# A tower of a recommender on one core: products by the gram per tile on half of TensorE's rows, in two banks, ahead of the channels' products

## The chip, the cores and the metric

The kernel runs on one core of a Trainium2 chip. The metric is the device time of one execution in microseconds (us). Engines: TensorE (PE; its weight loads are shown apart as PEld), VectorE (DVE), ScalarE (ACT), GpSimd (POOL) and SyncE (SP), each with its own queue that runs in order and waits on semaphores.

## What is computed

For 512 samples, 26 embedding rows each of 64 numbers are gathered. The reference, cut to what matters:

```python
def layer_norm(x, g, b):
    m = jnp.mean(x, axis=-1, keepdims=True)
    v = jnp.mean(jnp.square(x - m), axis=-1, keepdims=True)
    return (x - m) * jax.lax.rsqrt(v + EPS) * g + b

e = jnp.stack([tbl_i[ids[:, i]] for i in range(26)], axis=1)
x = layer_norm(dense_t @ Wd.T, gd, bd)
y = layer_norm(jnp.einsum('bnd,ed->bne', e, Ws), gs, bs)
y = layer_norm(jnp.einsum('bne,pn->bep', y, Wsi), gsi, bsi)
T = jnp.concatenate([x[:, None, :], jnp.swapaxes(y, 1, 2)], axis=1)
Z = jnp.einsum('bnd,bmd->bnm', T, T)
z = layer_norm(Z[:, TRIL_I, TRIL_J] @ Wl.T, gl, bl)[..., :384]
h = jnp.concatenate([z, dense_t], axis=1)
h = jnp.maximum(h @ W_top1 + b_top1, 0.0)
h = jnp.maximum(h @ W_top2 + b_top2, 0.0)
out = h @ W_top3
```

## The kernel before

**Tiles, windows, slots.** The samples go in 8 chunks of 64. A chunk is 13 tiles of 128 gathered rows (`TILES`), cut into 4 windows of 16 samples; `GROUP` gives a window's tiles: 4, 4, 2 and 3. So there are N = 32 windows. One loop over slots, `for n in range(SLOTS)` with SLOTS = N + 6, is written out for each of TensorE, VectorE and ScalarE. In slot n window n is transposed, window n-2 is mixed, n-3 goes to channels and n-4 gets its products. GpSimd gathers one tile after another, each by an indirect DMA (L307), with no wait on other engines; only one tile of chunk 4 comes row by row over SyncE's queue.

**A window's way.** `turn_rows` (L848) waits for the window's gathers and transposes its tiles in pairs into bank 0 (`etp`); ScalarE copies them (`copy_turned`, L657). `by_gram` (L861) multiplies a pair by the gram matrix of the embedding's weights: `gram` has it twice on the diagonal of a 128 x 128 matrix, so one product of 128 rows serves both tiles; a lone tile of a group of three takes the right half only. The result `qp` also lies in bank 0. VectorE multiplies it by the rows (`rows_by_gram`, L417) and sums (`variance`), ScalarE takes the root, VectorE inverts it and scales the rows (`scale_rows`, L435). `mix_rows` (L872) mixes the 26 rows of each sample into bank 1 (`up`), on tiles of 128 rows by 64 columns; ScalarE copies it (`copy_u`). `to_channels` (L892) multiplies by the weights in two halves of 64 rows, each into its own bank of the pair `vp`. ScalarE squares, VectorE sums, and `scale_channels` (L451) writes T. `products` (L916) makes T times T per sample.

**Blocks.** Every 8 windows (128 samples, block k) the products are turned into features (`turn_first`, `turn_second` on VectorE, `turn_tiles` and `turn_five` on TensorE), go through `out_products` (three parts of four matmuls of 512 columns, L957) and `out_five`, a layer norm, `turn_out`, `first_layer` (L1019), `second_layer` and `third_layer`. `block_at(n, d)` gives the block whose step stands d slots behind its 8th window's products; with it all block work is put into slots by hand. The last block has its own functions behind the loop.

**What sets the order.** Nothing but the order in which the calls stand in the slots' loops and the semaphores. `turn_rows(m)` waits on `qe_done` for VectorE's reading of the last window's `qp`, as both lie in bank 0; `mix_rows(m)` waits on `es_ok` for its scaled rows and on `u_copied`. The dense input's products use bank 1 (`x_bank`) before the mixing does. `keep_clock` fills waits at the end with matmuls whose result isn't used.

Of the kernel before, what the change touches and what calls it, by code (L numbers as in the profile page):

```python
# [90 lines left out]
def tower(nc, tables, ids, lone_ids, consts, hot, wst, wsi_rows, gs, bs, pair_shifts, wlt,  # L91
          dense_t, wdt, gd, bd, gl, bl, w1, b1, w2, b2, w3, out):
    ctx = ExitStack()
    with ctx:  # L94
# [96 lines left out]
        x_bank = ps[:, 1, :]  # L191
# [121 lines left out]
        def _(dve):  # L313
# [218 lines left out]
            for n in range(SLOTS):  # L532
                k = block_at(n, 3)
                if k is not None:
                    turn_second(k)
# [3 lines left out]
                k = block_at(n, 9, LAST - 1)  # L539
                if k is not None:  # L540
                    add_dense(k)
                if 0 <= n - WLM_SLOT < NQ:
                    low_weights(n - WLM_SLOT)
                if n == N + 3:
                    scale_out(LAST - 1)
                if n == N + 2:
                    moments_of_out(LAST - 1)
                k = block_at(n, 7, LAST - 1)
                if k is not None:
                    scale_out(k)  # L550
                if n == N - 1:
                    low_features(LAST - 1)
                if 0 <= n - 1 < N:
                    rows_by_gram(n - 1)
                if 0 <= n - 4 < N:
                    invert_channels(n - 4)
                if n == 0:
                    pair_coefficients(0)
                if 0 <= n - 1 < N:
                    variance(n - 1)  # L560
                if 0 <= n - 4 < N:
                    scale_channels(n - 4)
                if 0 <= n - 1 < N:
                    invert_rows(n - 1)
                if n == 1:
                    pair_coefficients(1)
                if 0 <= n - 3 < N:
                    squares_of_channels(n - 3)
# [4 lines left out]
                if k is not None:  # L573
                    turn_first(k, 0)
                if 0 <= n - 1 < N:
                    scale_rows(n - 1)
                if n == 3:
                    clear_turned()
                k = block_at(n, 1)
                if k is not None:  # L580
                    turn_first(k, 1)
# [20 lines left out]
        def _(act):  # L602
# [137 lines left out]
            for n in range(SLOTS):  # L740
                if 0 <= n - 4 < N:
                    std_of_channels(n - 4)
                k = block_at(n, 9, LAST - 1)
                if k is not None:
                    relu_first(k)
# [6 lines left out]
                if n == 0:  # L752
                    affine_x()
                k = block_at(n, 6, LAST - 1)
                if k is not None:
                    std_of_out(k)
                if 0 <= n - 3 < N:
                    square_channels(n - 3)
                if n == W5_SLOT + NT:
                    act.wait_ge(p_w5, 1)  # L760
                    nc.scalar.activation(wl5[:, :], fp, ACT.Copy).then_inc(a_w5, 1)
                if 0 <= n - 1 < N:
                    std_of_rows(n - 1)
                if n == N + 2:
                    std_of_out(LAST - 1)
# [4 lines left out]
                if n % NW == NW - 1 and n < N:  # L770
                    put_x(n // NW)
                if 0 <= n - 2 < N:
                    seed(n - 2)
                k = block_at(n, 3)
                if k is not None:
                    copy_all_features(k)
                if n == N + 3:
                    affine(LAST - 1, 0)
                    affine(LAST - 1, 1)
                if n == 1:  # L780
                    copy_sums()
                k = block_at(n, 7, LAST - 1)
                if k is not None:
                    affine(k, 0)
                for i in range(1, len(HD) // 2):
# [8 lines left out]
                k = block_at(n, 9, LAST - 1)  # L794
                if k is not None:
                    relu_second(k)
                k = block_at(n, 7, LAST - 1)
                if k is not None:
                    affine(k, 1)
                k = block_at(n, 7, LAST - 1)  # L800
# [23 lines left out]
        def _(pe):  # L824
# [8 lines left out]
            for bank in range(2, 6):  # L833
                last = nc.tensor.matmul(ps[:, bank, 0:HP], ones_1[:, :], ones_1[:, :].unsqueeze(1).broadcast_to([P, 2, P]),
                                        start=True, stop=True)
            last.then_inc(bits_ok, 1)
# [24 lines left out]
            def by_gram(m):  # L861
                w = m % NW
                pe.wait_ge(et_c, m + 1)
                if m == 0:
                    pe.wait_ge(a_gram, 2)
                for i, (t, new) in enumerate(pairs(w)):
                    lone, at = new - t, new - GROUP[w][0]
                    last = nc.tensor.matmul(qp[:, at:at + 2 - lone, :], et[:, m % 2, i, :], gram[:, D * lone:],  # L868
                                            start=True, stop=True)
                last.then_inc(q_done, 1)  # L870

            def mix_rows(m):  # L872
# [402 lines left out]
```

## Time and profile before

| what | us |
|---|---|
| median of 3 runs | 168.81 |
| lowest and highest run | 168.36, 170.68 |
| the profiled execution, device time | 168.31 |
| its span, first to last instruction | 166.5 |
| TensorE busy in the span | 152.7 |
| GpSimd busy in the span | 98.3 |

A row of a view of groups gives line, engine, operation, what is written and read, shapes, count, busy time and mean duration of one in ns, then idle time before the group and who ended it. Matmuls are pipelined, so their ends are modelled and records overlap. A PE row `64*128` uses 64 rows and 128 columns of the array. The chain of work that ended last is followed back from the last instruction, at each step to what released it.

### The profile page before, as it was taken

The numbers are of one execution on the slowest core, as the hardware profiler recorded it, in microseconds if no ns is written. First come the engines' busy times: TensorE is split into PE (matmuls) and PEld (weight loads), VectorE is DVE, ScalarE is ACT, GpSimd is POOL, SyncE is SP. The second block draws the span as 40 slices with busy tenths as digits, with TensorE's granted clock in tenths as the row PEclk, the third lists the DMA queues.
The fourth block names the chain that finished last, engine by engine and source line by source line (L and its number), as shares of the span: only waits on it lengthen the run. The fifth ranks groups of instructions, "written<-read, shape, count | busy, mean of one in ns | idle before, by whom it ended". The sixth has DMA issues, their size and how long they took to land.

```text
span 166.5 us, 5662 instructions
## 1 busy us (share of the span) xinstructions
PE 152.7 (92%) x2155; PEld 118.0 (71%) x2155; DVE 112.4 (68%) x319; ACT 100.1 (60%) x292; POOL 98.3 (59%) x107
## 2 busy tenths in 40 slices
PE   7398798898888997999999999999999899989994
PEld 6184454565567776877789888767998777779883
DVE  3627562657878979956975898569488766985520
ACT  3201335677878786765796689558767766653221
POOL 3777777777777777777777777777777600000000
PEclk9956999999999999999999999999999999999999
DMA  5831137111742111111111111111111100000000
GB/s 126 290 98 26 26 68 308 25 32 33 203 167 31 29 24 37 29 24 34 25 28 29 34 28 24 31 28 28 32 28 24 35 0 4 2 6 4 0 0 0
DMA packets 6609, 8.32 MB, mean 50 GB/s; under 512 B 3395, under 2 KB 4293, under 8 KB 6454
## 3 DMA queue, kind: packets, MB, share of 16 engines
q0 software_dynamic: 3296, 3.38, 10.3%
q1 hardware_dynamic: 2998, 4.41, 8.4%
q8 instruction: 17, 0.28, 0.7%
q10 hardware_dynamic: 288, 0.17, 0.4%
q14 instruction: 10, 0.08, 0.1%
HBM read 7.95 MB, written 0.00 MB: 48 GB/s over the span
## 4 chain that ended last, share of the span: by engine, by line
POOL 56%; issue 18%; PE 17%; DMA 3%; DVE 1%; ACT 1%; POOLq 1%
POOL emb L307 56%; DMA emb<-in_tables,idx 2%; PE ps L957 2%; PE ps L1019 2%; PE ps L1029 2%; PE ps L979 2%; PE ps L886 1%; PE ps L900 1%; PE ps L1039 1%; DMA ids_sb<-in_ids 1%; PE ps L1047 1%; PE ps L926 1%; PE ps L1008 1%; POOLq L94 1%; PE ps L1056 1%
## 5 line engine op out<-in xcount | busy, mean ns | idle before, releaser
L307 POOL DMA_INDIRECT emb<-in_tables,idx x103 | 98.1, 952 | 33.7 <-issue 31.1
L673 ACT ACTIVATE vsq<-ps 128x512 f32<-128x512 f32 x32 | 19.2, 599 | 14.3 <-PE ps L900 13.9
L886 PE MATMUL ps<-mix,es 128*64 128x64 f32 (+5 forms) x320 | 25.3, 280 | 0.0
L886 PEld LDWEIGHTS ps<-mix,es 128*64 128x64 f32 x320 | 19.9, 136 | 5.3 <-DVE es L435 0.8
L868 PE MATMUL ps<-gram,et 128*128 128x128 f32 (+1 forms) x112 | 20.6, 300 | 3.1 <-ACT et L657 2.7
L900 PE MATMUL ps<-u,wg 64*128 64x128 f32 x256 | 22.9, 297 | 0.2
L900 PEld LDWEIGHTS ps<-u,wg 64*128 64x128 f32 x256 | 16.8, 186 | 7.5 <-issue 5.0
L451 DVE TENSOR_TENSOR T<-ps,r 128x512 f32<-128x512 f32 x32 | 21.8, 680 | 0.1
L441 DVE TENSOR_REDUCE ss<-vsq 128x16 f32<-128x512 f32 x32 | 21.1, 659 | 0.0
L632 ACT ACTIVATE ps<-shift 128x512 f32<-128x512 f32 x32 | 19.2, 600 | 0.0
L868 PEld LDWEIGHTS ps<-gram,et 128*128 128x128 f32 x112 | 14.9, 190 | 5.5 <-ACT et L657 4.5
L926 PEld LDWEIGHTS ps<-T 128*32 128x32 f32 x1024 | 12.2, 110 | 9.3 <-issue 8.7
L417 DVE TENSOR_TENSOR qe<-ps,emb 128x256 f32<-128x256 f32 (+2 forms) x32 | 11.7, 366 | 10.5 <-PE ps L868 10.4
L685 ACT ACTIVATE zs<-ps 128x136 f32<-128x136 f32 x32 | 9.1, 283 | 13.9 <-PE ps L926 13.8
L926 PE MATMUL ps<-T 128*32 128x34 f32 x1024 | 15.2, 198 | 2.2 <-issue 2.2
L857 PE MATMUL ps<-const_sb,emb 128*128 128x128 f32 x56 | 12.9, 300 | 0.8 <-DMA emb<-in_tables,idx 0.5
L657 ACT ACTIVATE et<-ps 128x256 f32<-128x256 f32 x32 | 12.2, 381 | 2.4 <-PE ps L857 2.4
L667 ACT ACTIVATE u<-ps 128x256 f32<-128x256 f32 x32 | 12.0, 376 | 0.1
L435 DVE TENSOR_TENSOR es<-emb,rstd 128x256 f32<-128x256 f32 (+2 forms) x32 | 11.5, 361 | 0.0
L429 DVE RECIPROCAL rstd<-std 128x4 f32<-128x4 f32 (+2 forms) x32 | 5.4, 169 | 7.7 <-ACT std L662 6.8
L423 DVE TENSOR_REDUCE var<-qe 128x4 f32<-128x256 f32 (+2 forms) x32 | 10.5, 329 | 0.1
L662 ACT ACTIVATE std<-var,eps 128x4 f32<-128x4 f32 (+2 forms) x32 | 9.3, 291 | 1.2 <-DVE var L423 1.1
(137 smaller groups left out, 220.0 us busy)
## 6 DMA issues: line engine op xcount, KB each, us to landing
emb<-in_tables SPq DMA_DIRECT2D x128, 0.2 KB
emb<-in_tables,idx POOLq DMA_INDIRECT x103, 2.4
wl_sb<-in_wlt SPq DMA_DIRECT2D x1, 1280.0 KB, 6.4
w_sb<-in_w SPq DMA_DIRECT2D x2, 512.0 KB, 4.8
w_sb<-in_w SPq DMA_DIRECT2D x1, 768.0 KB
dn<-in_dense_t SPq DMA_DIRECT2D x1, 512.0 KB, 3.8
wsi_sb<-in_wsi_rows SPq DMA_DIRECT2D x1, 208.0 KB, 3.3
hot_sb<-in_hot SPq DMA_DIRECT2D x1, 160.0 KB
```

What stands on the lines that cost most here:

```text
L307: nc.gpsimd.indirect_dma_start(emb[:, c, t, :], None, tables, bass.IndirectOffsetOnAxis(ap=idx[:, at:at + 1], axis=0),).then_inc(gath[c][w ...
L441: nc.vector.tensor_reduce(ss[:, m % 2, :], vsq[:, m % 2, :].rearrange("p (s q) -> p s q", s=WIN), AX.X, ALU.add).then_inc(ss_ok, 1)
L451: nc.vector.tensor_tensor(T[:, c % 2, WIN * w:WIN * (w + 1), 2:C].rearrange("p (h s) q -> p h s q", h=2), vp[m % 2].rearrange("p h (s q) - ...
L632: nc.scalar.activation(vp[m % 2].rearrange("p h (s q) -> p h s q", s=HALF), shift[:, :].unsqueeze(1).unsqueeze(1).broadcast_to([P, 2, HALF ...
L657: nc.scalar.activation(et[:, m % 2, :, :], etp, ACT.Copy).then_inc(et_c, 1)
L667: nc.scalar.activation(u[:, m % 2, :], up, ACT.Copy).then_inc(u_copied, 1)
L673: nc.scalar.activation(vsq[:, m % 2, :].rearrange("p (h c) -> p h c", h=2), vp[m % 2], ACT.Square).then_inc(sq_ok, 1)
L857: last = nc.tensor.transpose(etp[:, i, :], emb[:, c, t:t + 2, :].rearrange("p t d -> p (t d)"), ident)
L868: last = nc.tensor.matmul(qp[:, at:at + 2 - lone, :], et[:, m % 2, i, :], gram[:, D * lone:], start=True, stop=True)
L886: last = nc.tensor.matmul(up[D * h:D * h + D, PROJ * s0:PROJ * (s0 + ns)], es[:, c % 2, t, :], mix[:, t, at:at + ns, :].rearrange("p b q - ...
L900: last = nc.tensor.matmul(vp[m % 2][:, h, at:at + HP // 2], wg[rows, :], u[rows, m % 2, at:at + HP // 2], start=False, stop=(at > 0), skip ...
L926: last = nc.tensor.matmul(gp[32 * j:32 * j + 32, C * g:C * (g + 1)], T[:, c % 2, s, 2:C], T[:, c % 2, s, :], start=True, stop=True)
```

## The change

Each tile of a pair gets its own product by the gram, on rows 0 to 63 or 64 to 127 of the array, and the two halves write to bank 0 and bank 1. So `rows_by_gram` reads two banks, and needs a second instruction for a group's odd tile. `mix_rows`, which writes bank 1, waits for that read, and `by_gram` for the copy of bank 1. The dense input's products move to bank 3, which a later `set_bits` prepares for the channels. In TensorE's loop `by_gram` comes last in a slot and `to_channels` first in the next, as before, but what stood at the slot's end and start between them (`hidden_dense`, `shift_weights`) is moved away. All three loops are reordered.

```diff
-        qp = ps[:, 0, 2 * P:2 * P + 4 * D].rearrange("p (t d) -> p t d", d=D)
+        qp = ps[:, 0:2, 2 * P:2 * P + 2 * D].rearrange("p b (i d) -> p i b d", d=D)
-        x_bank = ps[:, 1, :]
+        x_bank = ps[:, 3, :]
@@ VectorE, rows_by_gram
-                nc.vector.tensor_tensor(qe[:, m % 2, 0:t1 - t0, :], qp[:, 0:t1 - t0, :], emb[:, c, t0:t1, :],
-                                        ALU.mult).then_inc(qe_done, 1)
+                two = (t1 - t0) // 2 * 2
+                last = nc.vector.tensor_tensor(
+                    qe[:, m % 2, 0:two, :].rearrange("p (i b) d -> p i b d", b=2), qp[:, 0:two // 2, :, :],
+                    emb[:, c, t0:t0 + two, :].rearrange("p (i b) d -> p i b d", b=2), ALU.mult)
+                if two < t1 - t0:
+                    last = nc.vector.tensor_tensor(qe[:, m % 2, two, :], qp[:, two // 2, 1, :], emb[:, c, t0 + two, :],
+                                                   ALU.mult)
+                last.then_inc(qe_done, 1)
@@ ScalarE, seed
-                    act.wait_ge(bits_ok, 1)
+                    act.wait_ge(bits_ok, 2)
@@ TensorE, by_gram
+                if m >= 2:
+                    pe.wait_ge(u_copied, m - 1)
                 for i, (t, new) in enumerate(pairs(w)):
-                    lone, at = new - t, new - GROUP[w][0]
-                    last = nc.tensor.matmul(qp[:, at:at + 2 - lone, :], et[:, m % 2, i, :], gram[:, D * lone:],
-                                            start=True, stop=True)
+                    for h in range(new - t, 2):
+                        half = slice(D * h, D * h + D)
+                        last = nc.tensor.matmul(qp[:, i, h, :], et[half, m % 2, i, :], gram[half, half],
+                                                start=True, stop=True)
@@ TensorE, mix_rows
-                if m == 0:
-                    pe.wait_ge(a_s, 1)
+                pe.wait_ge(qe_done, min(m + 2, N))
```

The loops' new order, as far as it differs:

```
TensorE, slot n:   set_bits([3]) if n == 2; to_channels(n-3); out_products(2, 1) if n == 32; mix_rows(n-2);
                   turn_rows(n); out_products(k, 2) [d=5]; hidden_dense; keep_clock(4) if n == 34;
                   second_layer(k, 0) [d=9]; turn_out(k) [d=7]; first_layer(2, 0), (2, 1) if n == 37;
                   out_five(2) if n == 33; turn_tiles(k, 1) [d=3]; out_products(k, 0) [d=4];
                   out_products(2, 0) if n == 31; first_layer(k, 0), (k, 1) [d=8];
                   keep_clock(1) twice and turn_out(2) if n == 35; out_five(k) [d=5]; out_products(k, 1) [d=4];
                   out_products(2, 2) if n == 32; second_layer(k, 1) [d=9]; sums_of_x if n == 1;
                   first_layer(k, 2), (k, 3) [d=8]; turn_x if n == 0; products(n-4); shift_weights;
                   by_gram(n); turn_tiles(k, 0) [d=2, before 3]
before:            shift_weights; to_channels; mix_rows; ...; first_layer(k, 0), (k, 1) [d=8]; turn_rows; ...;
                   products(n-4); by_gram(n); keep_clock(1) and turn_out(2) if n == 34; hidden_dense
VectorE:           rows_by_gram stands ahead of scale_out(k), low_features(k) and turn_second(k) (before: behind
                   them); turn_second at d=2 (before 3); squares_of_channels ahead of invert_rows
ScalarE:           std_of_out(k) at d=7 (before 6), relu_second at d=10 (before 9), put_x behind the seed,
                   affine_x behind the first copies, copy_sums first in slot 1
```

## Rows read from the trace of the kernel before

**Rows 1.** The page's first part: busy time, share of the span, instructions per engine.
```profile
PE 152.7 (92%) x2155; PEld 118.0 (71%) x2155; DVE 112.4 (68%) x319; ACT 100.1 (60%) x292; POOL 98.3 (59%) x107
```

**Rows 2.** The page's chain that ended last, as shares of the span.
```profile
POOL 56%; issue 18%; PE 17%; DMA 3%; DVE 1%; ACT 1%; POOLq 1%
```

**Rows 3.** The gathers' line, 107 to 134: ns min/median/max, first and last start.
```profile
L307 POOL DMA_INDIRECT emb<-in_tables,idx x21: 940/944/966, 106.3 to 131.2; - x21
...
DMA to landing us min/median/max: 2.4/2.4/3.9
```

**Rows 4.** The tile emb, 131 to 134.5: the last gather.
```profile
DMA to landing us min/median/max: 2.4/2.4/2.4
```

**Rows 5.** The tile emb, 114.9 to 115.5: the last gather of slot 27.
```profile
L307 POOL DMA_INDIRECT emb<-in_tables,idx x1: 947/947/947, 115.0 to 115.0; - x1
...
DMA to landing us min/median/max: 3.9/3.9/3.9
```

**Rows 6.** The view of waits: total us, times, longest.
```profile
PEld ps L857 <- DMA emb<-in_tables,idx: 0.7, 1, 0.7
```

**Rows 7.** The chain in order of time: start, us to the next step, what.
```profile
127.48 3.74 DMA emb<-in_tables,idx
...
131.27 0.33 PE ps L857
131.60 0.47 PE ps L938 x4
...
134.55 0.37 PE ps L857 x2
134.92 1.87 PE ps L957 x8
...
137.18 0.59 PE ps L868 x4
137.77 0.65 PE ps L900 x8
```

**Rows 8.** Groups of instructions by line, shapes kept apart.
```profile
L886 PEld LDWEIGHTS ps<-mix,es 128*64 128x64 f32 x320 | 19.9, 136 | 5.3 <-DVE es L435 0.8
...
L868 PEld LDWEIGHTS ps<-gram,et 128*128 128x128 f32 x112 | 14.9, 190 | 5.5 <-ACT et L657 4.5
...
L417 DVE TENSOR_TENSOR qe<-ps,emb 128x256 f32<-128x256 f32 x16 | 6.6, 410 | 2.5 <-PE ps L868 2.5
L417 DVE TENSOR_TENSOR qe<-ps,emb 128x192 f32<-128x192 f32 x8 | 2.8, 356 | 7.4 <-PE ps L868 7.4
...
L417 DVE TENSOR_TENSOR qe<-ps,emb 128x128 f32<-128x128 f32 x8 | 2.3, 286 | 0.6 <-PE ps L868 0.5
```

**Rows 9.** The timeline of slots 28 and 29: start, us, engine, line.
```profile
125.53 0.71 PE L868 MATMUL ps<-gram,et 128*128 128x128 f32 x4
...
126.17 0.52 PEld L900 LDWEIGHTS ps<-u,wg 64*128 64x128 f32 x8
...
126.28 0.42 DVE L417 TENSOR_TENSOR qe<-ps,emb 128x256 f32<-128x256 f32 x1 [0.48 <-PE ps L868]
...
126.82 0.77 PE L886 MATMUL ps<-mix,es 128*64 128x64 f32 x10
```

**Rows 10.** The timeline of slot 18: VectorE's read of q and the mixing.
```profile
82.53 0.42 DVE L417 TENSOR_TENSOR qe<-ps,emb 128x256 f32<-128x256 f32 x1
82.71 0.64 PEld L886 LDWEIGHTS ps<-mix,es 128*64 128x64 f32 x10
```

**Rows 11.** The timeline of slot 27: first layer, then the transposes.
```profile
117.55 1.42 PEld L1019 LDWEIGHTS ps<-zn,w_sb 128*128 128x128 f32 x12
...
118.88 0.25 PEld L857 LDWEIGHTS ps<-const_sb,emb 128*128 128x128 f32 x2
```

**Rows 12.** The page's third part, one DMA queue: packets, MB, share.
```profile
q8 instruction: 17, 0.28, 0.7%
```

**Rows 13.** The same queue between 116 and 118 us.
```profile
q8 instruction: 1, 0.02, 4.3%
```

More of the change, by code:

```diff
@@ L532, in _ @@
             for n in range(SLOTS):
-                k = block_at(n, 3)
-                if k is not None:
-                    turn_second(k)
+                if 0 <= n - WLM_SLOT < NQ:
+                    low_weights(n - WLM_SLOT)
+                if n == N + 2:
+                    moments_of_out(LAST - 1)
+                k = block_at(n, 9, LAST - 1)
+                if k is not None:
+                    add_dense(k)
+                if n == N + 3:
+                    scale_out(LAST - 1)
+                if 0 <= n - 1 < N:
+                    rows_by_gram(n - 1)
+                if n == N - 1:
+                    low_features(LAST - 1)
+                k = block_at(n, 7, LAST - 1)
+                if k is not None:
+                    scale_out(k)
                 k = block_at(n, 4, LAST - 1)
@@ L799, in _ @@
                     affine(k, 1)
+                if n % NW == NW - 1 and n < N:
+                    put_x(n // NW)
                 k = block_at(n, 7, LAST - 1)
@@ L832, in _, with set_bits @@
             pe.wait_ge(fill_ok, 1)
-            for bank in range(2, 6):
-                last = nc.tensor.matmul(ps[:, bank, 0:HP], ones_1[:, :], ones_1[:, :].unsqueeze(1).broadcast_to([P, 2, P]),
-                                        start=True, stop=True)
-            last.then_inc(bits_ok, 1)
+            def set_bits(banks):
+                for bank in banks:
+                    last = nc.tensor.matmul(ps[:, bank, 0:HP], ones_1[:, :],
+                                            ones_1[:, :].unsqueeze(1).broadcast_to([P, 2, P]), start=True, stop=True)
+                last.then_inc(bits_ok, 1)
+            set_bits(range(2, 6))
             pe.wait_ge(ld_const, 16)
@@ L1108, in _ @@
             for n in range(SLOTS):
-                if 0 <= n - W5_SLOT < NT:
-                    shift_weights(n - W5_SLOT)
+                if n == 2:
+                    pe.wait_ge(a_s, 1)
+                    set_bits([3])
                 if 0 <= n - 3 < N:
                     to_channels(n - 3)
+                if n == N + 0:
+                    out_products(LAST - 1, 1)
                 if 0 <= n - 2 < N:
                     mix_rows(n - 2)
+                if n < N:
+                    turn_rows(n)
+                k = block_at(n, 5, LAST - 1)
+                if k is not None:
+                    out_products(k, 2)
+                for at, slot in enumerate(HD):
+                    if n == slot:
+                        hidden_dense(at)
+                if n == N + 2:
+                    keep_clock(4)
+                k = block_at(n, 9, LAST - 1)
+                if k is not None:
+                    second_layer(k, 0)
+                k = block_at(n, 7, LAST - 1)
+                if k is not None:
+                    turn_out(k)
+                if n == N + 5:
+                    first_layer(LAST - 1, 0)
+                    first_layer(LAST - 1, 1)
                 if n == N + 1:
                     out_five(LAST - 1).then_inc(o_done, 1)
-                if n == 0:
-                    turn_x()
+                k = block_at(n, 3)
+                if k is not None:
+                    turn_tiles(k, 1)
+                k = block_at(n, 4, LAST - 1)
+                if k is not None:
+                    out_products(k, 0)
+                if n == N - 1:
+                    out_products(LAST - 1, 0)
                 k = block_at(n, 8, LAST - 1)
@@ L1177, in _ @@
                     products(n - 4)
+                if 0 <= n - W5_SLOT < NT:
+                    shift_weights(n - W5_SLOT)
                 if n < N:
                     by_gram(n)
-                if n == N + 2:
-                    keep_clock(1)
-                    turn_out(LAST - 1)
-                for at, slot in enumerate(HD):
-                    if n == slot:
-                        hidden_dense(at)
+                k = block_at(n, 2)
+                if k is not None:
+                    turn_tiles(k, 0)
             first_layer(LAST - 1, 2)
```

130 lines of the change are left out of this document (45 added, 85 removed).

## The prediction

> **What bounds the kernel now.** I first read the page's busy shares: TensorE works 92% of the span [rows 1]. That alone would make every tenth of a microsecond on TensorE count. The page's chain that ended last says otherwise: 56% of it are the gathers on GpSimd's queue and 18% the gaps between them [rows 2]. Both are true, and the view of the gathers shows how. From 106.3 to 131.2 us there are 21 of them, one each 1.25 us, each about 0.94 us long, and each lands a median of 2.4 us after its start [rows 3]. Nothing in the change touches their pace. The last one starts at 131.2 [rows 3] and lands after 2.4 us [rows 4], at about 133.6. The transposes that need it (`turn_rows(31)`) stand in the chain at 134.55 [rows 7]: 0.9 us later, because TensorE was still busy. One slot earlier it is the other way round: the chain goes from a gather that took 3.74 us to land straight to TensorE at 131.27 [rows 7], and TensorE's weight side had stood idle 0.7 us for it [rows 6]. So TensorE and the gathers run at the same pace; TensorE starts later and catches up just before the end. The consequence is lopsided: what TensorE saves before slot 31 can bring at most 0.9 us, what it loses beyond its slack comes out in full. Behind 134.55 TensorE is the bound for the next 9 us (products of out, channels, mixing, one behind the other [rows 7]), and after the loop a chain of dependent layers follows that the diff leaves alone.
>
> **The change part by part.**
>
> *The products by the gram.* In before a pair of tiles is one fp32 product, which the trace shows as two weight loads and two matmuls. The line has 112 loads in all [rows 8], for 7 products in each of 8 chunks. Four of these (two pairs) take 0.59 to 0.64 us until the channels' first load: 0.59 in the chain, where the group has a lone tile [rows 7], and 125.53 to about 126.17 for four tiles [rows 9]. Where does this time go? A load of 128 columns lasts 190 ns in the records and one of 64 columns 136 [rows 8]: 54 ns for 64 columns, about 0.11 us for 128. The four steps follow each other at that pace: 4 x 0.11 = 0.44. The rest, 0.2, is the change of tile mode: the last product runs out and the next mode's first load is exposed. The channels' products do the same: eight matmuls, two side by side, so four steps, in 0.65 [rows 7] = 0.44 + 0.2.
> After the change each tile is its own product on half the rows: 13 per chunk instead of 7, moving 64 columns instead of 128, the two halves into two banks. If halves run side by side as the channels' do, a pair is again two steps. Is a step shorter, as only 64 columns move? The stationary side still has 128 columns, and its load is 0.11. I take no gain from the columns but about 0.05 at the group's end, where no load follows. What does go is the change of mode to the channels: 0.2. Sum from the first load of the gram to the mixing: before 0.64 + 0.65 = 1.29; after 0.44 + 0.06 + 0.33 + 0.2 = 1.03. Saving without any wait: 0.26 us a slot.
> The Trainium skill (TensorE: Matmul & The Clock Gate, section "LDWEIGHTS") says that a load's time goes by its columns, P / 1.2 ns, and not by its rows: 107 ns here. By that rule, half the rows alone bring nothing; the trace's 0.11 agrees. Its page TensorEngine Tiling (Array Packing), section "Key Properties", has the drain at a change of mode, of which the 0.2 above is this trace's size.
>
> *The new wait.* `q` now uses bank 1, which the mixing writes. So `mix_rows` waits on `qe_done`, for VectorE's reading of the slot's `q`; before, only the later `turn_rows` waited for it. Behind it on TensorE's queue stand turn_rows, all block work and products; for those wait ScalarE's copies and, through them, VectorE. How late is it? At 125.53 the gram starts, its records end at 126.24, VectorE reads from 126.28 to 126.70, and the mixing starts at 126.82 [rows 9]. After the change VectorE would start 0.05 earlier and the mixing could go at about 126.70 (0.05 for the signal): 0.1 earlier and not 0.26. With two tiles the read is 0.13 shorter (286 against 410 ns [rows 8]): 0.2 saved. With three tiles the read becomes two instructions, 0.29 plus about 0.21 for 64 columns (by the step of 70 ns from 286 to 356 [rows 8]) against 0.36: it loses about 0.05. Over a chunk: 2 x 0.1 + 0.2 - 0.05 = 0.35 saved on TensorE, about 0.09 a slot.
> That holds where VectorE is free. In slot 18 it isn't: it reads at 82.53 to 82.95, and the mixing had started at 82.71 [rows 10]. There the new wait costs 0.3. For an estimate I allow for it in about one slot of three. Some of it is free, as the products of that slot wait for VectorE anyway; where it counts it takes back the gain of two or three slots. Bounds for the pace: 0.2 a slot gained, 0.15 lost; I take about 0.05 gained.
>
> *Moved work.* Half of the block's transposes (`turn_tiles(k, 0)`) goes to the slot before; four blocks take 0.47 [rows 7], so 0.2 leaves slot 30. It now stands between gram and channels, so there the mode saving is lost, three times. The first layer's first two parts (`first_layer(k, 0)` and `(k, 1)`) go from ahead of `turn_rows` to behind it. In slot 27 before, TensorE used its wait for the gathers to do them: 12 loads from 117.55 on, then the transposes at 118.88 [rows 11]. The gather they need started at 115.0 and landed after 3.9 us [rows 5], at 118.9. In the changed order this cover is gone: TensorE would stand from 117.5 to 118.9 and do 1.3 us of layers after. If the gather lands in the median 2.4, at 117.4, nothing is lost. So this move costs 0 or 1.3 there. `turn_second` a slot earlier lengthens VectorE's burst in three slots: 0 to 0.5 each, in the pace above. The second use of bank 3 at slot 2 (one more pair of fill matmuls) and the order of the first slots: -0.5 to +0.5, with room, as TensorE has all slots up to 27 to make it up.
>
> *The last slots.* `out_products(2, 1)` moves from slot 31 to slot 32, between channels and mixing. The eight matmuls took 1.87 [rows 7]; half is now later but still ahead of slots 33 to 35, so the sum is the same, plus 0.2 for one more change of mode, minus 0.2 for the gram of slot 31 that now joins the channels. Net 0.
>
> **Sum.** Behind `turn_rows(31)`: 0. Ahead of it: between -0.9 (landing of the last gather) and + what the pace loses. With a pace gain of 0.05 over slots 9 to 30, about 1 us, less 0.4 for the transposes' extra modes and 0.5 as an even share of the first layers' move, I get -0.1 to -0.3: I take -0.2. The profiled execution took 168.31 (span 166.5); it becomes 168.1. The median of the runs shown is 168.81, 0.5 above it; so 168.6.
>
> **Rivals.**
> *The first layers' cover is missed.* If slot 27's gather is late again, the products there come 1.2 later; 0.6 comes back in slot 30, where TensorE then no longer waits 0.6 for its late gather. +0.7 over the sum's zero: 169.5. For it: the late landing of 3.9 [rows 5]. Against it: in the 2 us of that gather's packets lies one packet of the instruction queue [rows 13], of 17 in the run [rows 12]. If those feed TensorE, 2 x 2155 instructions [rows 1] over 17 are 254 for one, and the change adds 2 x 96 before the end; the late landing would then move to another slot. Chance 0.2.
> *Slower: the read of q sets the pace.* If VectorE reads on average over 0.26 us later than the mixing could start, each slot is longer than before. At 0.4 late on average, 22 slots lose 0.14, that is 3.1, less 0.9 of slack and with 0.2 of slot 30's order: +2.4, 171.2. From 0.45 on it is over 2%. For it: slot 18 and the longer burst. Against it: VectorE works 68% [rows 1]. Chance 0.12.
> *The halves don't run side by side.* Then the gram has 26 steps a chunk instead of 14, and the read of q ends 12 x 0.11 = 1.3 later over a chunk. Less the 0.35 saved that is 0.97 lost; over the 5.5 chunks of slots 9 to 30 that makes 5.3, less 0.9 of slack: +4.4, 173.2. Against it: the channels' products in the same mode run two at a time. Chance 0.04.
> *Faster: TensorE waits for the gathers alone.* No cover missed, late reads all free: -0.9 before slot 31, and up to 0.5 from earlier reads behind it: 167.4 to 167.9. Chance 0.14.
> The rest, 0.5, is the sum's own case, 168.0 to 169.2.
>
> **Numbers.** Predicted 168.6. The range has to hold the fast case, the missed cover and half of the slower one: 167.4 to 170.8. A measurement of this kernel can tell about 2% from no change: 165.4 and 172.2. Faster 0.02 (nothing above reaches it, as the last landing stands at 133.6), slower 0.08 (the last third of the slower rival and the halves), same 0.90.
>
> **What would show it.** Gram and channels: the time from the first load of one to the mixing's first, 1.03 to 1.2 where it was 1.29; 208 loads on the gram's line. New idle of TensorE ahead of the mixing, released by VectorE's product. Transposes of slots 27, 30 and 31 at their gathers' landings: at 133.7 for slot 31 if TensorE keeps pace, beyond 134.6 if it doesn't. Last gather still at 131.2. The prediction is wrong if gathers start later, if the gram's group is longer than 0.5, or if the tail from the last transposes to the end, 32 us, changes by over 0.5.

## The result and the profile after

| what | before | after |
|---|---|---|
| median, us | 168.89 (168.36 to 170.68) | 172.66 (172.36 to 173.07) |
| ratio, 95% interval | | 1.026 (1.0225 to 1.0294) |
| profiled execution: device time, span | 168.31, 166.5 | 172.36, 170.6 |
| first transpose of slot 31 | 134.5 | 138.5 |

The kernel is 2.6% slower, outside the range forecast. The page after gives the busy shares [rows 1], the granted clock, and the chain's shares by engine [rows 2]:

```profile
PE 154.2 (90%) x2253; PEld 119.3 (70%) x2253; DVE 115.1 (67%) x327; ACT 100.4 (59%) x292; POOL 99.0 (58%) x107
...
PEclk9999985899999999999999999999999999999999
...
PE 69%; DVE 12%; ACT 12%; issue 4%; DMA 2%; SPq 1%; DVEq 0%; ACTq 0%
```

TensorE works only 1.5 us more than before and the span is 4.1 us longer. GpSimd, 56% of the chain before, is gone from it: TensorE no longer waits for any gather. The gathers themselves are little changed [rows 3]:

```profile
L308 POOL DMA_INDIRECT emb<-in_tables,idx x21: 940/944/1073, 106.8 to 131.9; - x21
...
DMA to landing us min/median/max: 2.3/2.4/3.5
```

The last one starts 0.7 us later and lands at about 134.3, but the transposes that need it start at 138.50. So the question is who made TensorE late, and where. The start of `turn_rows` in each slot serves as a ruler, and it is the same in every experiment. It gives this table (us later than in the kernel before, from the first weight load of the line in each slot):

```
kernel            slot 2    3      4      9      13     17     22     27     31
after             +1.17  +2.52  +1.60  +3.86  +3.84  +3.29  +4.34  +2.99  +4.02
sums_back         -1.00  -1.75  -2.66  -0.41  +0.23  +0.77  +1.83  +0.47  +1.57
order_sums        -1.84  -2.65  -3.56  -2.62  -0.85  +1.46  +2.76  +1.63  +3.01
order_only        -0.02  -0.82  -1.74  -0.96  +0.28  +0.18  +1.48  +0.35  +1.71
start_back        +0.80  +0.89  +1.04  +2.40  +2.40  +2.12  +3.20  +1.83  +2.87
fill              +3.19  +2.44  +1.53  +3.79  +3.79  +3.24  +4.31  +2.95  +3.98
fill_small        +1.17  +0.42  -0.49  +1.75  +1.75  +1.19  +2.25  +0.88  +1.92
gate_in_before    +0.08  +0.08  +0.08  +1.41  +2.14  +2.26  +2.59  +3.27  +3.34
gram_in_before    +0.88  +0.98  +1.12  +2.47  +3.13  +3.27  +3.54  +4.16  +4.24
q_first           +1.54  +1.62  +0.71  +2.60  +2.59  +2.05  +3.12  +1.77  +2.80
sums_q_first      -0.31  -1.06  -1.97  -0.07  -0.09  -0.01  +1.06  -0.30  +0.74
best              -1.28  -2.03  -2.94  -1.04  -0.42  -0.01  +0.92  +1.33  +1.09
```

The ruler has a trap where the diff moves work from one side of `turn_rows` to the other. In slots 4 to 8 the kernel before does one more `shift_weights` ahead of it, which holds TensorE about 0.9 us (gram to channels 1.50 us with it, 0.64 without). So the new order looks 0.9 better there than it is, in all rows but start_back, gate_in_before and gram_in_before, and slot 9 takes this back. Two parts of the first layer do the same in slot 27 (about 1 us; not in best), and `turn_tiles(k, 0)` makes the new order look about 0.4 worse in slot 22 (not in best). In slots 2, 3, 9, 13, 17 and 31 no moved work lies between.

Nearly all of the 4 us is there by slot 9: 2.5 by slot 3, 1.3 more by slot 9, and only 0.2 in the 22 slots behind. From slot 31 to the end the kernel takes 170.6 - 138.5 = 32.1 us, before 166.5 - 134.5 = 32.0.

**The start.** The timeline of slots 1 and 2 after (start, duration, engine, line, operation; in brackets the idle time before it and who ended it):

```profile
22.30 0.17 ACT L659 ACTIVATE sumx<-ps 128x4 f32<-128x4 f32 x1 [2.71 <-PE ps L1105]
22.37 0.29 ACT L669 ACTIVATE std<-var,eps 128x4 f32<-128x4 f32 x1
...
22.69 0.18 DVE L436 RECIPROCAL rstd<-std 128x4 f32<-128x4 f32 x1 [3.03 <-ACT std L669]
...
22.98 0.66 PE L881 MATMUL ps<-gram,et 64*128 64x64 f32 x8 [0.72 <-ACT et L664]
...
24.43 0.40 DVE L442 TENSOR_TENSOR es<-emb,rstd 128x256 f32<-128x256 f32 x1
24.77 0.40 DVE L419 TENSOR_TENSOR qe<-ps,emb 128x256 f32<-128x256 f32 x1
...
25.32 1.33 PE L899 MATMUL ps<-mix,es 128*64 128x160 f32 x10 [1.04 <-DVE qe L419]
...
26.85 3.62 PE L1097 MATMUL ps<-dn,w_sb 128*128 128x512 f32 x4
```

`copy_sums` (L659) now stands first in ScalarE's slot 1 and waits 2.71 us for TensorE's `sums_of_x` (L1105). Behind it on the queue stand the window's root (L669) and the copy of the transposed rows (L664); VectorE waits 3.03 us for the root, TensorE for the copy. The rows that come out of it are ready at 24.83. The first mixing waits a little longer, for the new wait: VectorE reads `q` behind those rows, until 25.17, and the mixing starts at 25.32. Then the clock: four matmuls of 512 columns in `hidden_dense` (L1097) take 3.62 us, where the same four in the experiment sums_back, at full clock, take 1.88. The stretches (start and end, length, busy time of PE, PEld, DVE, ACT, POOL, granted clock, DMA share, GB/s) show the same:

```profile
17.00:21.00 4.00, 3.38 (x20) 1.99 (x19) 2.54 (x9) 1.35 (x2) 3.09 (x4) 1.00 0.13 27
21.00:24.20 3.20, 2.48 (x20) 1.76 (x18) 1.37 (x6) 1.21 (x4) 2.59 (x3) 1.00 0.15 31
24.20:31.00 6.80, 5.76 (x22) 2.93 (x22) 1.96 (x7) 2.05 (x5) 4.97 (x7) 0.50 0.62 221
31.00:36.00 5.00, 4.53 (x81) 3.58 (x79) 3.89 (x15) 4.05 (x13) 3.78 (x5) 1.00 0.13 27
```

For 6.8 us TensorE has the lower of its two levels, 1.2 GHz, just when its 512-wide products run. Before had such a stretch too (0.62 on average from 10 to 17 us), but ahead of slot 0, until 15.3. There it cost little. gate_in_before, an experiment below with the same start (+0.08 in slots 2 to 4), shows it. These are its products of the dense input and its transposes of them, then the same two groups in before:

```profile
9.89 3.78 PE L1066 MATMUL ps<-wd_sb,dn 128*128 128x128 f32 x16
...
16.88 0.66 PE L1073 MATMUL ps<-const_sb,xn 128*128 128x128 f32 x4 [1.34 <-DVE xn L375]
```

```profile
9.82 3.78 PE L1065 MATMUL ps<-wd_sb,dn 128*128 128x128 f32 x16
...
16.81 0.66 PE L1072 MATMUL ps<-const_sb,xn 128*128 128x128 f32 x4 [0.58 <-DVE xn L375]
```

In both, 16 products of 128 columns take 3.78 us: 0.21 from one start to the next, where the four behind take 0.11. So both run these 16 at the lower level. In gate_in_before the granted clock is on record only from 13.85 on, at full, and a row that shows 1.00 ahead of that says nothing. Its clock rose 1.5 us sooner than that of before, and its next four 512-wide products took 2.08 us instead of 2.84. It was no earlier for it: both kernels then wait for VectorE's `xn`.

**The new wait.** An undisturbed slot of four tiles after, against [rows 9]:

```profile
130.05 0.66 PE L881 MATMUL ps<-gram,et 64*128 64x64 f32 x8
130.49 0.53 PEld L913 LDWEIGHTS ps<-u,wg 64*128 64x128 f32 x8
...
130.76 0.42 DVE L419 TENSOR_TENSOR qe<-ps,emb 128x256 f32<-128x256 f32 x1 [0.82 <-PE ps L881]
...
131.30 0.63 PEld L899 LDWEIGHTS ps<-mix,es 128*64 128x64 f32 x10 [0.28 <-issue]
```

The channels come 0.44 behind the gram, where it was 0.64: the change of tile mode is gone, as forecast. But the mixing starts 0.12 behind VectorE's read (130.76 + 0.42 = 131.18, then 131.30), and so 1.25 behind the gram against 1.29. A disturbed slot, number 5:

```profile
36.84 0.72 ACT L760 ACTIVATE wlm_hi<-wl_sb,cf 128x512 fp32r<-128x512 f32 x1
37.02 0.52 PEld L881 LDWEIGHTS ps<-gram,et 64*128 64x128 f32 x8 [0.76 <-issue]
...
37.59 0.75 DVE L403 SCALAR_TENSOR_TENSOR wlm_lo<-wl_sb,cf,wlm_hi 128x512 fp32r<-128x512 f32 x1 [1.17 <-ACT wlm_hi L760]
...
38.26 0.42 DVE L419 TENSOR_TENSOR qe<-ps,emb 128x256 f32<-128x256 f32 x1
...
38.80 0.63 PEld L899 LDWEIGHTS ps<-mix,es 128*64 128x64 f32 x10 [0.81 <-issue]
38.83 0.74 PE L899 MATMUL ps<-mix,es 128*64 128x64 f32 x10 [0.64 <-DVE qe L419]
```

VectorE has `low_weights` (L403) ahead of the read and waits 1.17 us for ScalarE in it. The read is late, and TensorE stands: gram to mixing 1.78. In before the read of this slot started at 36.65, and the mixing beside it at 36.66.

### The profile page after: what moved, and what is told of

Same layout as the page of the kernel before. It is cut to its first block, busy times and chain, and to the rows that moved or that the text cites. A ratio compares the mean times of both kernels' runs of the same rounds, so it can differ in the third digit from the quotient of the medians.

```text
span 170.6 us, 5899 instructions
## 1 busy us (share of the span) xinstructions
PE 154.2 (90%) x2253; PEld 119.3 (70%) x2253; DVE 115.1 (67%) x327; ACT 100.4 (59%) x292; POOL 99.0 (58%) x107
## 4 chain that ended last, share of the span: by engine, by line
PE 69%; DVE 12%; ACT 12%; issue 4%; DMA 2%; SPq 1%; DVEq 0%; ACTq 0%
PE ps L899 12%; PE ps L913 9%; PE ps L881 8%; PE ps L970 5%; PE ps L1032 5%; PE ps L939 4%; PE ps L867 4%; PE ps L1060 3%; PE ps L1097 3%; ACT u L674 2%; ACT et L664 2%; PE ps L1078 2%; DMA wsi_sb<-in_wsi_rows 2%; DVE wlm_lo L403 2%; PE ps L1042 2%
## 5 line engine op out<-in xcount | busy, mean ns | idle before, releaser
L899 PEld LDWEIGHTS ps<-mix,es 128*64 128x64 f32 x320 | 20.6, 139 | 11.7 <-issue 7.4
L913 PE MATMUL ps<-u,wg 64*128 64x128 f32 x256 | 23.5, 290 | 0.1
L448 DVE TENSOR_REDUCE ss<-vsq 128x16 f32<-128x512 f32 x32 | 21.7, 677 | 1.0 <-ACT vsq L680 0.8
L419 DVE TENSOR_TENSOR qe<-ps,emb 128x256 f32<-128x256 f32 (+1 forms) x32 | 11.3, 354 | 15.1 <-PE ps L881 14.9
L881 PEld LDWEIGHTS ps<-gram,et 64*128 64x128 f32 x208 | 15.2, 188 | 9.0 <-issue 5.5
L881 PE MATMUL ps<-gram,et 64*128 64x64 f32 x208 | 19.6, 290 | 1.7 <-ACT et L664 1.2
L913 PEld LDWEIGHTS ps<-u,wg 64*128 64x128 f32 x256 | 18.7, 188 | 1.1 <-issue 0.3
L692 ACT ACTIVATE zs<-ps 128x136 f32<-128x136 f32 x32 | 9.1, 284 | 15.3 <-PE ps L939 15.2
L669 ACT ACTIVATE std<-var,eps 128x4 f32<-128x4 f32 (+2 forms) x32 | 9.4, 292 | 5.4 <-DVE var L430 5.1
L664 ACT ACTIVATE et<-ps 128x256 f32<-128x256 f32 x32 | 12.2, 381 | 0.0
L453 DVE RECIPROCAL r<-sd 128x16 f32<-128x16 f32 x32 | 7.8, 245 | 3.9 <-ACT sd L684 3.8
```

The lines of the kernel that those rows point to most:

```text
L448: nc.vector.tensor_reduce(ss[:, m % 2, :], vsq[:, m % 2, :].rearrange("p (s q) -> p s q", s=WIN), AX.X, ALU.add).then_inc(ss_ok, 1)
L664: nc.scalar.activation(et[:, m % 2, :, :], etp, ACT.Copy).then_inc(et_c, 1)
L881: last = nc.tensor.matmul(qp[:, i, h, :], et[half, m % 2, i, :], gram[half, half], start=True, stop=True)
L899: last = nc.tensor.matmul(up[D * h:D * h + D, PROJ * s0:PROJ * (s0 + ns)], es[:, c % 2, t, :], mix[:, t, at:at + ns, :].rearrange("p b q - ...
L913: last = nc.tensor.matmul(vp[m % 2][:, h, at:at + HP // 2], wg[rows, :], u[rows, m % 2, at:at + HP // 2], start=False, stop=(at > 0), skip ...
```

## The experiments

### The stall of the sums

Theory A: the start is lost to `copy_sums` and what it holds up. Its rival: to the wait for the read of `q` from slot 2 on. sums_back is the changed kernel with that copy where it was before; start_back puts back the whole start: this, `affine_x` and `turn_x`, and the two that stood between gram and channels.

```diff
 # ScalarE, slot n
-                if n == 1:
-                    copy_sums()
                 k = block_at(n, 7, LAST - 1)
                 ...
                     copy_all_features(k)
+                if n == 1:
+                    copy_sums()
```

```diff
 # start_back in addition: TensorE, slot n
-                hidden_dense(at)           # behind out_products(k, 2)
-                shift_weights(n - W5_SLOT) # ahead of by_gram
+                shift_weights(n - W5_SLOT) # ahead of to_channels
 ...
                     by_gram(n)
+                hidden_dense(at)
```

> The changed kernel, with ScalarE's copy of x's sums in slot 1 back behind the seed and the turned rows' copy, as before. Theory A, the start: that copy waits for TensorE's sums, which now stand behind two 512-wide products; the roots, VectorE's rows and the first mixing wait behind it. Then the first mixing comes about 1 us earlier, and TensorE idles less ahead of it, so that the half clock of 24.2 to 31.0 us falls away or loses less: 1.0 to 2.5 us of the 4 come back, 170.2 to 171.7. Theory B, the gate: the new wait of the mixing on VectorE's read costs in all slots. Then the start changes little: at most 0.5, 172.2 or more. Theory C, the clock alone: as A if the half clock goes, no change if it stays.

> The changed kernel with all of the first slots' order as before: x's sums, x's turn and its affine copy, the dense input's products behind the gram, and the weights' shift between gram and channels. Theory A: slots 0 to 9 then run as before, the 3.9 us lost up to slot 9 come back, and 168.5 to 169.5 is left. Theory B: 1 us comes back at most, 171.5 or more.

Measured: sums_back 169.49 (168.91 to 170.02), ratio 1.0062 (1.0031 to 1.0093); start_back 171.15, 1.0149 (1.0081 to 1.0218). Both miss what was expected: sums_back brings back more than theory A's 1.0 to 2.5 us, and start_back lies between the two theories. One copy's place is worth 3 of the 4 us. At slot 2 sums_back stands 2.17 earlier than after, at slot 3 4.27 earlier: 2.2 for the stall, 2.1 for the clock, which has no low stretch behind slot 0 now (its only one on record is from 7.6 to 14.4 us). With the stall gone the new order is the faster one at the start: TensorE is 1.75 ahead of before at slot 3. It ends 1.57 behind, though. Two things take the lead away: up to slot 9 it loses 1.34, as much as after does (2.52 to 3.86), and from slot 13 on TensorE waits for gathers again. The waits of sums_back from 34 to 140 us (in total, times, longest):

```profile
PEld ps L867 <- DMA emb<-in_tables,idx: 3.0, 7, 0.7
```

Its gathers also end later than before's, 132.7 against 131.2 [rows 3]. The gathers of 30 to 45 us show why (duration of one, least, median, longest): 

```profile
L308 POOL DMA_INDIRECT emb<-in_tables,idx x12: 940/945/1462, 29.9 to 45.0; - x12
```

A few gathers of 1.3 to 1.5 us among those of 0.94 put all behind them back by 1.3 us, and GpSimd has no slack to make it up. What lengthens them wasn't tried. At the end sums_back is held by its gathers: the last one starts at 132.7 and takes 3.3 us to land, and the transposes of slot 31 start as soon as it has, at 136.05. In start_back the new order's lead is given up and nothing is gained for it: from slot 4 to slot 8 it loses 1.71 (1.04 to 2.75), and after loses 1.70, so the place of `shift_weights` isn't the cause of that loss.

### The clock

Is the second part really the clock? fill_small adds 3 and fill 9 matmuls of 256 columns to the changed kernel, in slots 1 and 2, to keep TensorE at work in the stall. The results of the added matmuls aren't used.

```diff
 # TensorE, slot n; fill_small: 2 and 1, fill: 5 and 4
                 if n == 2:
                     pe.wait_ge(a_s, 1)
+                    fill(3, 2)
                     set_bits([3])
 ...
+                if n == 1:
+                    fill(2, 1)
                 if n < N:
                     by_gram(n)
```

> The changed kernel with idle TensorE filled in slots 1 and 2: four more fill matmuls ahead of the second gram product and five ahead of bank 3's fill, none on data that is used. Theory C, the clock: the half clock of 24.2 to 31.0 goes, and with it 1.5 to 3 us: 169.5 to 171. Theory A without the clock: the stall is made by ScalarE's order and stays; the fills cost 0 to 0.5: 172.5 to 173.2.

> The changed kernel with fewer fills: one more fill matmul in slot 1 and two in slot 2, short enough to lie in TensorE's idle time there. With five and four the clock stayed at full in slots 2 and 3, but they cost as much as that brought. If three keep the clock too, slot 3's transposes come 2.1 us earlier at no cost: 170.2 to 171. If the clock falls all the same: 172.3 to 172.9.

Measured: fill 172.27, 1.0211 (1.0141 to 1.028), between its two theories; fill_small 170.27, 1.0097 (1.0062 to 1.0132), as expected. In both no low stretch follows slot 0. The one on record, 8.5 to 15.3 us, lies ahead of the first added matmul. This is fill_small:

```profile
3.00:8.50 5.50, 2.62 (x8) 1.42 (x6) 3.16 (x8) 1.12 (x4) 4.28 (x5) 1.00 0.93 272
8.50:15.30 6.80, 6.50 (x23) 5.27 (x24) 2.65 (x11) 0.67 (x3) 5.24 (x6) 0.50 0.31 80
15.30:32.00 16.70, 15.24 (x100) 9.65 (x100) 9.31 (x35) 8.11 (x21) 12.51 (x13) 1.00 0.34 107
```

fill_small stands at slot 2 exactly where after stands (+1.17), and from slot 3 to slot 31 by 2.1 us earlier in each slot of the table: with the stall left in, that is the price of the low clock. With nine matmuls, fill pays with the added matmuls themselves what the clock gives (slot 2 at +3.19). The other executions agree: nine of the ten of fill_small have spans of 167.9 to 169.2 us (the tenth 170.6), the four of after 170.6 to 171.3. That the stall alone brings the lower clock isn't shown: order_only below has a stall of 1.8 us and no low stretch behind it.

### The gate alone, the gram alone, the order alone

The change has three parts that can be had apart. gate_in_before is the kernel before with nothing but the wait; gram_in_before has the whole gram part (half rows, two banks, wait, bank 3) in the old order; order_only is the new order with the old gram in one bank and no wait.

```diff
 # gate_in_before: TensorE, mix_rows
                 if m:
                     pe.wait_ge(u_copied, m)
+                pe.wait_ge(qe_done, min(m + 2, N))
```

```diff
 # order_only, against the changed kernel: TensorE, mix_rows and by_gram
-                pe.wait_ge(qe_done, min(m + 2, N))
 ...
-                    for h in range(new - t, 2):
-                        half = slice(D * h, D * h + D)
-                        last = nc.tensor.matmul(qp[:, i, h, :], et[half, m % 2, i, :], gram[half, half],
+                    lone, at = new - t, new - GROUP[w][0]
+                    last = nc.tensor.matmul(qp[:, at:at + 2 - lone, :], et[:, m % 2, i, :], gram[:, D * lone:],
```

> The kernel before with one wait added: the mixing waits for VectorE's read of the last slot's q. The gram's products stay as they are, in one bank. Theory G: the wait alone makes most of what the gram's part cost in the old order (3.6 us): 171 to 172.5, with the mixing 0.11 us behind the read in each slot. Rival: the loss came from the halves' products, the second instruction on VectorE and bank 3's fill; then 169.0 to 169.8.

> The kernel before, in its own order, with the gram's part alone: halves in two banks, the two-bank read, the new waits, x in bank 3 with its second fill. Theory A: the new gram by itself costs little; VectorE's late reads in slots 5 to 8, 13, 14 and 18 take 0.5 to 2 us before the slack to the gathers absorbs some: 168.5 to 170.5. Theory B: the gate shows here as in the changed kernel, and more, as VectorE's order is not suited to it: 172 or more.

> The changed kernel's order with the gram of before: pairs of tiles on the whole array, q in bank 0, one read, no wait of the mixing on it; x stays in bank 3. Theory A and G together: ScalarE's order still makes the stall of slots 1 and 2 (rows are scaled late), about 2 us, and perhaps the half clock; the 2.2 us of slots 5 to 9 and the 0.9 of slot 13 go: 169 to 170.5. If the new order alone were at fault: 172 or more. If it costs nothing without the wait: 168.3 to 169.

| kernel | median, us | ratio, interval | slot 3 to slot 31 |
|---|---|---|---|
| gate_in_before | 171.90 | 1.0185 (1.0138 to 1.0231) | +3.26 |
| gram_in_before | 172.43 | 1.0227 (1.0158 to 1.0295) | +3.26 |
| order_only | 170.54 | 1.0104 (1.0059 to 1.0149) | +2.53 |

One added wait, with no other edit, costs 3.0 us (171.90 less 168.87 of before on the same chip). The waits of gate_in_before from 34 to 140 us name it, and slot 8 is an example (start, duration):

```profile
PE ps L887 <- DVE qe L417: 4.9, 11, 1.0
```

```profile
47.35 0.66 PE L868 MATMUL ps<-gram,et 128*128 128x128 f32 x4
...
49.70 0.35 DVE L417 TENSOR_TENSOR qe<-ps,emb 128x192 f32<-128x192 f32 x1
...
50.20 0.76 PE L887 MATMUL ps<-mix,es 128*64 128x96 f32 x10 [0.63 <-DVE qe L417]
```

The gram had been done for 1.7 us when VectorE came to read it. The half-row gram behind that wait gives nothing back over 28 slots (3.26 both times; counted from slot 4, it is 0.14): what it saves on TensorE is waited away. (Its start is 0.9 later by slot 3, where bank 3 is prepared; that is outside this difference.) The new order alone, free of the wait, loses nothing in slots 4 to 8 (-1.74 to -1.87), where after loses 1.70; the 0.9 that its row shows at slot 9 is the ruler's. The wait has a part in the stall of the start as well: without it the copy's place costs 1.8 us by slot 2 (order_only -0.02, order_sums below -1.84), with it 2.2. order_only loses its lead at slot 13, where it waits 2.1 us for a gather, and 1.5 behind slot 17; with 170.54 it ends at the upper edge of what was expected. So the wait isn't everything: the block work's new places cost something too in slots 17 to 31. Which of them does stays open.

### Mends

q_first puts `low_weights` behind the read of `q` on VectorE. sums_q_first has both mends. best has both and in addition `first_layer(k, 0)` and `(k, 1)` ahead of `turn_rows`, and `turn_second` and `turn_tiles(k, 0)` at d = 3, as before. order_sums is order_only with the sums' copy back: the new order at its best, without the new gram.

```diff
 # q_first: VectorE, slot n
-                if 0 <= n - WLM_SLOT < NQ:
-                    low_weights(n - WLM_SLOT)
 ...
                 if 0 <= n - 1 < N:
                     rows_by_gram(n - 1)
+                if 0 <= n - WLM_SLOT < NQ:
+                    low_weights(n - WLM_SLOT)
```

```diff
 # best in addition: TensorE, slot n (and turn_second at d = 3 on VectorE)
+                first_layer(k, 0), first_layer(k, 1)   # d = 8, ahead of turn_rows
                     turn_rows(n)
 ...
+                turn_tiles(k, 0)                       # d = 3
                 turn_tiles(k, 1)
 ...
                     by_gram(n)
-                turn_tiles(k, 0)                       # d = 2
```

> The changed kernel with VectorE's low parts of the weights (slots 5 to 8) behind its read of q instead of ahead of it. Theory G, the gate: the mixing always starts 0.11 us after that read; in slots 5 to 8 the read stands behind a 0.75 us instruction that itself waits for ScalarE, and the mixing idles 0.8 us for it. Then slots 5 to 9 lose about 1.5 us less: 170.9 to 171.5. Rival: the loss there comes from the weights' shift, now between products and gram; then no change, 172.3 to 172.9.

> The changed kernel with two of these: the sums' copy late and the low parts behind the read of q. If the 1.5 us of slots 5 to 9 were the binding part they come on top of the sums' copy: 168.3. If, with the sums' copy alone, TensorE already waits for the gathers from slot 12 on, they are worth little: 169.0 to 169.8.

> The changed kernel with five pieces of its order put back to where they cost less: the copy of x's sums late in slot 1, the low parts of the weights behind VectorE's read of q, the first layer's first parts ahead of turn_rows, and the block's turned columns and first transposes in the same slot as the others. Theory: TensorE then reaches the gathers' pace by slot 12, and from there the gathers set the pace to the end; the last transposes stand at the last landing, 133.7 to 136 by how evenly the gathers start: 167.6 to 169.5, same as before. It beats before by more than 0.5 only if the last landing isn't later than 133.7. If the mixing's wait still costs in the other slots: 169.5 to 170.5.

> The changed order with the gram of before and the sums' copy late. Slots 0 to 11 are then ahead of before by 2 us or more, TensorE waits for the gathers from slot 11 on, and what is left is the new order's loss in slots 19 to 22 and 27 to 30, seen as about 1 us in the kernel with the sums' copy first: 169.3 to 170.3. If the early lead counted: 168.5 or less.

| kernel | median, us | ratio, interval |
|---|---|---|
| q_first | 171.90 | 1.0195 (1.0144 to 1.0246) |
| sums_q_first | 169.16 | 1.0052 (1.0029 to 1.0076) |
| best | 169.32 | 1.0054 (1.0028 to 1.008) |
| order_sums | 170.5 | 1.012 (1.0083 to 1.0156) |

q_first lies between its two theories. From slot 4 to slot 8 it loses 0.8 instead of 1.7, but slot 9 costs 1.07 instead of 0.55, so its edit brings 0.4 us in all. The rest of what it gains in the table is the start, +0.71 at slot 4 instead of +1.60, where its edit does nothing: the low stretch behind slot 1 is shorter (25.3 to 28.7 us). Together with the sums it brings no gain that can be told from none: 1.0062 becomes 1.0052. Taking back the block work's moves changes nothing either. sums_back, sums_q_first and best all wait for gathers and stay 0.5 to 0.6% above before. No version tried beats the kernel before.

order_sums was expected at 169.3 to 170.3 and came out at 170.5 (its profiled execution is the slowest of four, 171.51). It is 2.7 us ahead at slot 3 and 2.6 at slot 9, waits 2.1 us for the gather of slot 13, and then runs at half clock:

```profile
57.00:60.00 3.00, 2.47 (x55) 1.94 (x54) 2.89 (x8) 2.19 (x8) 2.25 (x3) 1.00 0.12 25
60.00:64.60 4.60, 2.52 (x56) 1.95 (x55) 4.22 (x12) 1.99 (x7) 3.52 (x4) 1.00 0.17 33
64.60:71.40 6.80, 6.71 (x89) 5.21 (x74) 2.70 (x7) 3.97 (x13) 5.19 (x6) 0.50 0.14 28
71.40:76.00 4.60, 4.60 (x65) 3.60 (x64) 2.74 (x8) 2.57 (x9) 3.47 (x4) 1.00 0.13 28
```

From slot 13 to slot 17 it falls from -0.85 to +1.46. Being early ended in a wait, and the wait was followed by the lower clock. order_only waits as long at slot 13, keeps the full clock and loses nothing from there to slot 17 (+0.28 to +0.18), so the 2.3 us are to be put down to the clock.

## Why the prediction was wrong, point by point

**What bounds the kernel: right, and used in one direction only.** The gathers' pace is the floor under every version: order_only and order_sums lost their lead in the wait for the gather of slot 13, and sums_back ends on the landing of its last one. That TensorE's losses "come out in full" was also in the text. The error was in what it would lose.

**The step that failed first: the order of the first slots, "-0.5 to +0.5, with room, as TensorE has all slots up to 27 to make it up".** It holds three terms, and none has that size. By slot 3 the new order gains 1.75 (sums_back), the stalled copy costs 2.17 and the lower clock 2.10: together +2.52. The diff shows the copy at the head of ScalarE's slot 1, and its product (`sums_of_x`) late in TensorE's. Following that one instruction through the queues would have given the stall; the clock was not thought of at all, though the profile of before had its low stretch close by. And the room did not exist: with a gain of 0.05 a slot TensorE would make up 1 us in 20 slots. In the end it made up nothing.

**The second: the wait for the read of `q`, sized from slot 18 as 0.3 in one slot of three, "some of it free".** Its mechanism was right, and stood as the slower rival with 0.12. The slots with `low_weights` ahead of the read weren't looked at: from slot 4 to slot 8 TensorE loses 1.70 us in a row, and 1.34 of it is left at slot 9. The rival asked for 0.4 late on average in 22 slots and gave 171.2; the wait alone measured 171.90. The trace of before had its size: in 11 slots (5 to 8, 13 to 15, 18, 23, 26 and 31) the mixing starts ahead of the read's end, by 0.22 to 0.91 us, 4.0 in all. gate_in_before waits in 11 slots, most of them the same, for 4.9 in all. Late reads come in clusters, where VectorE itself waits for somebody, and an average hides them.

**The gram's own size: right in its parts, and worth little.** Gram to channels fell by the 0.2 of the mode change, 0.64 to 0.44. Half the columns brought nothing beyond it: eight loads on 64 rows last 0.52 together, one of 0.19 and three more steps of 0.11, and the matmuls end after 0.66, as the four of 128 rows do (slot 8 of gate_in_before). Two run side by side, so the rival of halves one behind the other is out. The line has 208 loads, as forecast. By the rule of the Trainium skill (TensorE: Matmul & The Clock Gate, section "LDWEIGHTS"), that a load goes by its columns, this was to be so; the trace agrees with its step of 0.11.
With the wait, gram to mixing: four tiles 1.29 to 1.25 (forecast 0.1 saved), two tiles 1.07 to 0.90 where nothing else stands between (0.2 forecast, 0.17 measured; in slots 18 and 26 it stays at 1.07), three tiles 1.23 to 1.24 (forecast -0.05, the second read took 0.21 as said). The term that was too small is the signal from VectorE to TensorE, put at 0.05 and measured at 0.12. Over a chunk that leaves 0.24 of the 0.35 at best, and the 1.25 lies outside the 1.03 to 1.2 that the prediction wanted to see.

**The pace of slots 9 to 30: +0.05 a slot forecast.** After's delay goes from 3.86 to 4.02 in 22 slots, so this third term, about 1 us, is gone as well. Up to slot 17 after makes up 0.57. From slot 17 to slot 25 it loses 0.65 (3.29 to 3.94), and neither kernel waits for a gather there: before does so in one slot of the 22, for 0.7 us [rows 6], after in none. Order and wait each lose in that stretch when they are alone: order_only 1.07, gate_in_before 0.77. Which instruction does it in the new order stays open.

**Moved block work.** The missed cover of `first_layer` in slot 27 did not occur, but for a reason that the prediction did not have: TensorE stood 4.0 us behind the landing there, and a late gather could not hurt. At the other end, where TensorE is close to the gathers, best takes the move back and is no faster than sums_q_first. That rival of 169.5 is neither shown nor needed.

**Last slots, gathers and tail.** Net 0 for the last slots and a tail of 32 us: right, 32.1 against 32.0. The last gather was to stay at 131.2 and started at 131.9, which the prediction had named as a sign of being wrong; nothing waited for it, so it is not the cause.

**The sum.** Forecast -0.2 at `turn_rows(31)`, measured +4.02: +2.52 from the start, +1.34 up to slot 9, +0.16 from the rest.

## What to carry to other kernels

When a diff reorders queues, take each moved instruction that waits for another engine, and read off who stands behind it in its queue: one copy of four columns cost 2.2 us here, and the lower clock that came with it another 2.1. When a diff moves work across the point that is measured, correct the ruler first: uncorrected, this one puts 0.9 us in the wrong slots. Price a new wait slot by slot at the places where its releaser is itself waiting, not by one typical slot. And slack has to be shown as slack: an engine at 92% with a gain of 0.05 a slot can't make up anything.

## What the runs showed of the hardware

Behind slot 0 TensorE's granted clock fell to its lower level, 1.2 GHz, in three of the thirteen profiled kernels: from 24.2 to 31.0 us in after, from 25.3 to 28.7 in q_first and from 64.6 to 71.4 in order_sums. Ahead of the fall TensorE had been partly idle: 2.48 us busy of 3.2 in after, 2.52 of 4.6 in order_sums. But order_only has the stall of the start and the wait of slot 13, and shows no such stretch. So idle time alone doesn't tell whether it comes. Its place decides its price: 2.1 us over the 512-wide products of slot 2, 2.3 in the middle of the loop, and nothing to be seen ahead of slot 0, where the next products waited for VectorE anyway.

A granted clock of 1.00 in a row can also mean that nothing is on record yet. In five kernels (after, order_only, order_sums, gate_in_before, gram_in_before) the record begins at 13.4 to 14.0 us, while their matmuls of 128 columns ahead of that start 0.21 us apart, and 0.11 behind it. The distance between like matmuls settles which level it was.

A gather instruction of GpSimd is not always 0.94 us: 1.46 at the longest in sums_back. SyncE's queue reads single rows beside it there, but it does so in before too, where the longest of 30 to 45 us is 1.14; the cause is open. Three long ones (1.27, 1.46 and 1.41) are 1.3 us more than three of 0.94, and its last gather starts 1.5 us later than that of before.
